# Attention and a quantised feed-forward on one core: both ends of the attention part reordered

### What is the reference?

```python
h  = layernorm(x)                                  # no affine part
q  = (h @ Wq)            -> 16 heads of 32
kv = (context @ Wkv)     -> k, v, 16 heads of 32
a  = softmax1(where(mask, -max, q k^T / sqrt(32))) # one extra zero logit
x  = x + (a v) @ Wproj + bproj

def quant_act(x):                                  # 8 bits, scale from a quantile
    amax = maximum(quantile(abs(x), 0.995), 1e-5)
    return clip(round(x * 127 / amax), -128, 127) * amax / 127
def quant_w(w):                                    # ternary, scale from the mean
    gamma = mean(abs(w)) + 1e-5
    return clip(round(w / gamma), -1, 1) * gamma

h   = layernorm(x) * ln_g + ln_b
h   = gelu(quant_act(h) @ quant_w(w1))             # 512 -> 2048
out = x + quant_act(h) @ quant_w(w2)               # 2048 -> 512
```

### What was edited?

Start. Group 0's rows are stacked by engines: ScalarE copies the first band of keys and queries, VectorE the low parts, GpSimd the second band of keys; of group 0 the sync queue keeps only the third band of queries. The low half of the transposed input comes straight from PSUM on VectorE, so the fp32 copy of it falls away. The Q projection goes chunk by chunk with the keys' banks; the scores for the maxima go by head halves instead of by tiles. The keys of batch 1 and the values are made later, inside group 0. Four quarters of the weights have a place each, and all eight sums follow group 0's queries; x of groups 4 to 7 is loaded behind them. Statistics of tiles 4 to 7 stand inside the row maxima.

End. The guesses begin inside the last group on ScalarE, and their counts stand between its projections on TensorE; the last piece of weights is evacuated behind them. In the last group VectorE's normalising of three tiles of group 6 moves behind the four head outputs. The selection's chain is shorter: no count over all candidates, fewer steps in a round, and the minimum above the threshold is found beside the flag.

```diff
 # sync queue
-            load_x0(1)
-            load_x0(2)
-            ...
-            stack_k(0)
+            load_x0(1)
+            def stack_q_first():
+                for c in range(CC):
+                    sp.wait_ge(S["act_q"], c + 1)
+                    for i in range(HPC):
+                        sp.dma_start(qst[2 * D:3 * D, HPC * c + i, :], qT_h[D * i:D * (i + 1), c, :])\
+                            .then_inc(S["qst_in0" if c < 2 else "qst_in"], 16)
...
-            stack_q(0, first=True)
-            for g in range(3, GROUPS - 2):
-                load_x0(g)
+            stack_q_first()
+            load_x0(2)
             sp.dma_start(wp_raw, wproj.rearrange("(k p) n -> p k n", p=P)).then_inc(S["ld_wp"], 16)
+            load_x0(3)
+            stack_max(0)
             stack_k(1)
-            stack_max(0)
 # GpSimd
-            transpose_low(0)
-            ...
-            mask_and_bias(0, first=True)
+            nc.gpsimd.tensor_copy(mask_bv[:, :, 0:KEYS], mask_uv[:, 0:GT, :]).then_inc(S["pool_mask"], 1)
+            ...
+            for i in range(HPC):
+                pool.wait_ge(S["pool_zero"], 5 + i)
+                nc.gpsimd.tensor_copy(kst[D:2 * D, 0, i:HEADS:HPC, 0:KEYS], kT_h[0][D * i:D * (i + 1), :, :])\
+                    .then_inc(S["pool_zero"], 1)
             ...
             normalise(1)
+            pool.wait_ge(S["ld_bc"], 64)
+            bias(0, first=True)
 # ScalarE
             def load_quarter(n):
-                if n >= 2:
-                    act.wait_ge(S["act_sum"], n - 1)
+                if n >= 4:
+                    act.wait_ge(S["act_sum"], n - 3)
...
+            def evacuate_q_first():
+                def high(c):
+                    act.wait_ge(S["pe_q"], c + 1)
+                    nc.scalar.activation(qT_h[:, c, :], bank[c], ACT.Copy, scale=1.0 / WSCALE).then_inc(S["act_q"], 1)
+                def rows(c):
+                    act.wait_ge(S["act_q"], c + 1)
+                    for i in range(HPC):
+                        nc.scalar.copy(qst[0:D, HPC * c + i, :], qT_h[D * i:D * (i + 1), c, :]).then_inc(S["act_qst"], 1)
+                for c in range(2):
+                    high(c)
+                    rows(c)
+                high(2)
+                high(3)
+                ...
+                rows(2)
+                rows(3)
+            def guess_count():
+                smp.wait()
+                nc.scalar.activation(junk3[:, 0:SAMPLE], cand1[:, 0:SAMPLE], ACT.Sign, bias=c_neg, accum_out=cnt_s)\
+                    .then_inc(S["smp_cnt"], 1)
 ...
                 if not last:
                     evacuate_q(g + 1, lambda: reciprocal(g, CC - 1))
                 else:
+                    guess_start()
+                    guess_count()
                     reciprocal(g, CC - 1)
-            normalise_first()
             act.wait_ge(S["ld_wq"], 16)
             nc.scalar.activation(wq_h, wq_raw, ACT.Copy, scale=WSCALE).then_inc(S["act_wq"], 1)
+            normalise_first()
+            for t in range(GT):
+                act.wait_ge(S["pe_xt"], t + 1)
+                nc.scalar.copy(xnT_h[:, :, t * P:(t + 1) * P], bank[X_BANK0[t]].rearrange("p (k n) -> p k n", k=CC))\
+                    .then_inc(S["act_xh"], 1)
 ...
+            load_quarter(0)
+            act.wait_ge(S["dve_kT"], CC)
+            for i in range(HPC):
+                nc.scalar.copy(kst[0:D, 0, i:HEADS:HPC, 0:KEYS], kT_h[0][D * i:D * (i + 1), :, :])\
+                    .then_inc(S["act_qst"], 1)
+            for n in range(1, 4):
+                load_quarter(n)
 ...
-            load_quarter(0)
-            load_quarter(1)
-            ...
-            abs_sums(0, 2)
-            evacuate_q(0)
-            abs_sums(2, 8)
+            evacuate_q_first()
+            abs_sums()
             act.wait_ge(S["ld_wp"], 16)
             nc.scalar.activation(wp_h, wp_raw, ACT.Copy, scale=WSCALE).then_inc(S["act_wp"], 1)
+            for b in range(BATCH):
+                act.wait_ge(S["pe_v"], b + 2)
+                nc.scalar.copy(vmain[:, b, :], bank[V_MAIN[b]]).then_inc(S["act_v"], 1)
 ...
             group(GROUPS - 1, last=True)
-            for w in range(2):
-                evacuate_piece(GROUPS - 1, w, w)
             for i in range(GUESSES):
-                smp.wait()
-                nc.scalar.activation(junk3[:, 0:SAMPLE], cand1[:, 0:SAMPLE], ACT.Sign, bias=c_neg, accum_out=cnt_s)\
-                    .then_inc(S["smp_cnt"], 1)
                 act.wait_ge(S["smp_tot"], i + 2)
                 ...
+                if i + 1 < GUESSES:
+                    guess_count()
+            for w in range(2):
+                evacuate_piece(GROUPS - 1, w, w)
 # VectorE
+            for t in range(GT):
+                dve.wait_ge(S["act_xh"], t + 1)
+                cols = slice(t * P, (t + 1) * P)
+                tt(xnT_l[:, :, cols], bank[X_BANK0[t]].rearrange("p (k n) -> p k n", k=CC), xnT_h[:, :, cols],
+                   ALU.subtract).then_inc(S["xn_low"], 1)
             split_k(0)
-            ln_first(c0, GT, 2 * GT).then_inc(S["dve_lnrest"], 1)
+            for i in range(HPC):
+                copy(kst[2 * D:3 * D, 0, i:HEADS:HPC, 0:KEYS], kT_l[0][D * i:D * (i + 1), :, :])\
+                    .then_inc(S["dve_ones"], 1)
 ...
             # in row_maxima
+                    if first and k == 2:
+                        ch.wait()
+                        ln_first(ch, GT, GT, GT).then_inc(S["dve_lnrest"], 1)
+                    t, cp, quad = max_unit(k, first)
 ...
             # in turn
-                    if not first:
+                    if not first and not (last and c):
                         h_tile(ch, g - 1, c)
+                if last:
+                    for t in range(1, GT):
+                        h_tile(ch, g - 1, t)
 ...
             # selection, in a round
-                ch.link(ts(c_idx, c_idx, -1.0, c_add, ALU.add, ALU.mult))
-                ch.link(tt(c_D, c_D, c_idx, ALU.add))
-                if r + 1 < ROUNDS:
-                    ch.link(ts(c_add, c_add, 1.0 / 32, None, ALU.mult))
-                    ch.link(ts(thr, iota, c_add, c_D, ALU.mult, ALU.add))
+                ch.link(stt(c_D, c_idx, step, c_Dm, ALU.mult, ALU.add))
+                if r + 1 < ROUNDS:
+                    ch.link(ts(thr, iota, finer, c_D, ALU.mult, ALU.add))
 ...
-            ch.mark(ts(junk1, cand1, c_t, None, ALU.is_gt, ALU.add, accum_out=c_ncnt))
+            ch.mark(ts(cnt_s, d8[:, 7:8], c_D, None, ALU.is_gt))
 ...
             dve.sem_inc(S["dve_flag1"], 1)
+            dve.wait_ge(S["pe_min"], 1)
+            nc.vector.tensor_reduce(row_min[0:1, 0:1], bank[6][0:1, 0:P], AX, ALU.min).then_inc(S["dve_min"], 1)
+            dve.wait_ge(S["pe_min"], 2)
+            scale_of(ch, bank[6][:, P:P + 1])
 # TensorE
+            def project_q_first():
+                for c in range(CC):
+                    pe.wait_ge(S["dve_kT"], c + 1)
+                    for n, (w, xt) in enumerate(((wq_h, xnT_h), (wq_l, xnT_h), (wq_h, xnT_l))):
+                        ...
+            def guess(first, end):
+                for i in range(first, end):
+                    pe.wait_ge(S["smp_cnt"], i + 2)
+                    pe.wait_ge(S["smp_step"], 3 * i + 2)
+                    mm(bank[7][:, 0:1], ones_h, cnt_s, start=True, stop=True).then_inc(S["smp_tot"], 1)
 ...
             # in group: first
                 if first:
-                    pe.wait_ge(S["dve_max"], 2 * GT)
-                    values_rest()
+                    pe.wait_ge(S["dve_max"], 2 * GT - 1)
+                    keys(1)
+                    pe.wait_ge(ld_wkv[1], 16)
 ...
                 if first:
+                    values_rest()
                     values_main(0)
-                    pe.wait_ge(S["dve_mt"], 1)
                     values_main(1)
 ...
             # in group: last
+                if last:
+                    guess(0, 4)
 ...
                 project(g, 0)
+                if last:
+                    guess(4, 5)
                 project(g, 1)
+                if last:
+                    guess(5, 6)
 ...
             project(GROUPS - 1, 2)
+            guess(6, 7)
             project(GROUPS - 1, 3)
+            guess(7, GUESSES)
             for w in range(2):
                 transpose_piece(GROUPS - 1, w, w)
```

More of the change, by code:

```diff
@@ L234, in build @@
         piece_T = piece_t[:, 0:PIECE].bitcast(bf16)
+        kT_h, kT_l = [[at.bitcast(fp16).rearrange("p (c m) -> p c m", c=CC) for at in (
+            late_t[:, 2 * n:2 * n + n2 // 4],
+            late_t[:, n2 // 4:n2 // 2] if n == 0 else piece_t[:, 3 * PIECE - n2 // 4:3 * PIECE])] for n in (0, n2 // 4)]
         ctx_bv = piece_t[:, 0:2 * C].rearrange("p (b c) -> p b c", b=2)
         ctxT = piece_t[:, 2 * C:2 * C + CC * BATCH * KEYS].rearrange("p (k b m) -> p k b m", k=CC, b=BATCH)
-        quarters = [xs_t[:, QTR * (GROUPS - 2 + n % 2):QTR * (GROUPS - 1 + n % 2)] for n in range(8)]
```

(135 more changed lines are left out.)

190 lines of the change are left out of this document (95 added, 95 removed).

### What did one profiled run look like?

One profiled execution on the slowest core, in us unless ns is written; L12 is line 12 of the kernel. 1 busy time (PEld: TensorE's weight loads), 2 busy tenths in 40 slices (PEclk: granted clock), 3 DMA queues, 4 the chain that ended last, 5 costly groups with the idle time before them and its releaser, 6 DMA issues.

```text
span 987.1 us, 15153 instructions
## 1 busy us (share of the span) xinstructions
PE 803.7 (81%) x4755; PEld 381.2 (39%) x4787; DVE 801.0 (81%) x1921; ACT 548.7 (56%) x719; POOL 325.4 (33%) x241
## 2 busy tenths in 40 slices
PE   5749989999999999999999971169999300999998
PEld 4433343353443533524435221034444100555554
DVE  6858766789889888898897767659999887788885
ACT  4634435527535365264443516248777566888884
POOL 1602395295583873946826161000000000000000
PEclk9869998999999999999999995569999755899999
DMA  9894011310312113103121115026773001569992
GB/s 337 231 365 133 21 29 44 98 31 27 112 44 74 38 44 102 54 12 99 44 82 30 45 64 234 0 85 270 293 293 121 0 1 44 222 199 363 362 363 109
DMA packets 56695, 126.48 MB, mean 128 GB/s; under 512 B 13725, under 2 KB 27165, under 8 KB 51409
## 3 DMA queue, kind: packets, MB, share of 16 engines
q1 hardware_dynamic: 53152, 113.05, 32.8%
q10 hardware_dynamic: 3505, 12.95, 3.6%
HBM read 69.58 MB, written 46.14 MB: 117 GB/s over the span
## 4 chain that ended last, share of the span: by engine, by line
PE 44%; DVE 33%; SPq 7%; issue 6%; ACT 4%; DMA 2%; POOL 2%; DVEq 0%; ACTq 0%; POOLq 0%
PE quad L1706 11%; DVE mid L1234 9%; DVE m_max L959 5%; SPq L373 5%; PE quad L1490 5%; PE quad L1404 4%; DVE piece L1263 4%; PE quad L1696 3%; PE quad L1470 2%; PE quad L1475 2%; PE quad L1467 2%; PE quad L1479 2%; PE quad L1431 2%; SPq L349 2%; PE quad L1455 2%
## 5 line engine op out<-in xcount | busy, mean ns | idle before, releaser
L630 ACT ACTIVATE wmix<-quad 128x512 f32<-128x512 f32 x160 | 81.8, 609 | 152.3 <-PE quad L1455 152.3
L1706 PE MATMUL quad<-wmix,piece 128*128 128x512 bf16 x496 | 113.7, 383 | 1.0 <-issue 0.2
L1646 PE MATMUL quad<-wmix,stage 128*128 128x512 bf16 x512 | 113.2, 382 | 1.3 <-ACT stage L744 1.3
L959 DVE TENSOR_REDUCE m_max<-quad 128x8 f32<-128x1240 f32 x64 | 90.0, 1448 | 12.2 <-PE quad L1436 12.2
L522 POOL TENSOR_TENSOR stage<-late,stage 128x512 f16<-128x512 f32 x32 | 46.7, 1460 | 156.5 <-DVE stage L982 156.5
L1404 PE MATMUL quad<-wmix,stage 128*128 128x512 f16 x384 | 90.6, 392 | 6.6 <-POOL stage L522 5.7
L1490 PE MATMUL quad<-stage,wmix 128*128 128x512 f16 x384 | 87.7, 386 | 5.3 <-POOL stage L515 5.3
L1646 PEld LDWEIGHTS quad<-wmix,stage 128*128 (+1 forms) x512 | 50.2, 99 | 61.0 <-issue 3.3
L1706 PEld LDWEIGHTS quad<-wmix,piece 128*128 128x128 bf16 x512 | 49.3, 99 | 54.4 <-issue 2.4
L818 ACT COPY piece<-quad 128x2048 bf16<-128x2048 bf16 x32 | 59.6, 1863 | 16.9 <-PE quad L1696 16.6
L1431 PE MATMUL quad<-mask_b,mats 128*128 128x310 bf16 x256 | 46.8, 306 | 25.9 <-DMA qst<-stage 15.8
(11 more groups left out here) (272 smaller groups left out, 1764.6 us busy)
## 6 DMA issues: line engine op xcount, KB each, us to landing
stage<-z_spill SPq DMA_DIRECT2D x24, 1024.0 KB, 7.7
z_spill<-qst SPq DMA_DIRECT2D x24, 512.0 KB, 2.8
z_spill<-piece SPq DMA_DIRECT2D x18, 512.0 KB, 2.6
xs<-in_w ACTq DMA_DIRECT2D x8, 1024.0 KB, 8.2
piece<-in_w SPq DMA_DIRECT2D x16, 512.0 KB, 4.2
x_spill<-xs SPq DMA_DIRECT2D x8, 1024.0 KB, 3.9
qst<-x_spill SPq DMA_DIRECT2D x32, 256.0 KB, 7.7
out<-qst SPq DMA_DIRECT2D x32, 256.0 KB, 7.4
```

The source lines that it names most:

```text
L630: nc.scalar.activation(PT[:, c % 2, i, :], bank[i], ACT.Exp, scale=SCALE)\
L959: nc.vector.tensor_reduce(m_maxv[:, k // 2, :, 2 * (k % 2):2 * (k % 2) + 2], src.rearrange("p i (c m) -> p i c m", c=2), AX, ALU.max)\
L1646: last = mm(dst[:, n * GW:(n + 1) * GW], hqT[:, k, bass.ds(P * t, P)], w1T[:, k, j:j + per_bank, :], start=k == 0, stop=k == CC - 1)
L1706: last = mm(bank[4 + k % 4], q2T[:, k % 2, j, :], w2T[:, j // JP, j % JP, :], start=j == 0, stop=j == JT - 1)
```

### What were the times without the change?

| | |
|---|---|
| time, median of 3 runs | 987.57 us (986.21 to 989.02) |
| the profiled execution | 988.93 us |
| its span in the profile | 987.1 us |
| mean granted clock of TensorE | 0.915 |
| TensorE (PE) busy | 803.7 us, 81% |
| VectorE (DVE) busy | 801.0 us, 81% |
| ScalarE (ACT) busy | 548.7 us, 56% |
| GpSimd (POOL) busy | 325.4 us, 33% |
| 25 to 50, 50 to 75 us: TensorE busy; granted clock | 18.3 us, 12.2 us; 0.85, 0.67 |
| 150 to 520 us: TensorE busy; granted clock | 353.5 us; 0.99 |
| 600 to 625, 625 to 652 us: TensorE busy; granted clock | 2.2 us, 4.9 us; 0.50, 0.50 |

### What did the forecast say?

The prediction saw the critical path shortened at two places, group 0's small stores and the end, where VectorE becomes the limit. Terms of -12, -8.5 and -5 us were summed to -25 us, giving 962 us, range 954 to 974 us.

### What happened to the run time?

Faster: a run takes 2.8% less time than it did.

The changed kernel takes 960.41 us (median of 4 runs, 957.09 to 962.62) against 988.26 us before; the ratio is 0.9716 (95% interval 0.9692 to 0.9739). The prediction was 962 us, in a range of 954 to 974 us. The profiled execution took 960.62 us, its span is 958.6 us.

The account below looks back on a forecast made before the run.

Parts of the forecast that it names:

- The start, forecast -12 us: Group 0: two thirds of the small stores go to three engines, 16 us off, some 4 us back, net -12 us.
- Its price for them: Group 0, sync queue: 12 stores of keys and 24 of queries issued at about 0.6 us each, last landing at 60.4 us.
- Its step that 16 us go: Group 0: stacking ends at 42 to 45 us on ScalarE and VectorE instead of 60.4 us, 16 us off.
- The step that some 4 us come back: Group 0: LayerNorm statistics of four tiles between the reductions and the small values matmul behind them cost some 4 us.
- The guesses, forecast -8.5 us: Last group: guesses inside it end near 600 us, VectorE becomes the limit, selection starts near 613 instead of 621.7 us.
- The delay: Last group: projections alternate with guesses, so the last sum (591.0 us) may come 1 to 2 us later.
- The selection, forecast -5 us: Selection: loses one full pass of 1.28 us, about a dozen links of 0.15 to 0.2 us; minimum beside the flag.
- The way to come out slower: Groups 1 to 7: TensorE clock 0.92 instead of 0.99 adds 27 us, kernel 990 us; chance of slower 0.07.

### Why was the prediction right?

The main cause of the 28 us, and the largest part that a run isolates, is that group 0's scores no longer wait for 36 small stores from one queue. With the same bands of keys and queries stored by the sync queue again, and everything else changed, the kernel took 970.5 instead of 960.4 us: the copies by three engines are worth 10.1 us. The whole start is worth 14.7 us (975.1 us with the end changed alone, 960.4 us with both), and the whole end 13.6 us (975.1 us against 988.8 us of the kernel before, measured beside it).

**The start, forecast -12 us, measured -14.7 us.** The forecast named the right chain: the keys of group 0 split at 23.3 us, then 36 small stores in a row, the last landing at 60.4 us. Its price for them, about 0.6 us each, left out that the first alone held the queue for 8.84 us and another for 1.68 us; at 0.64 us from one store to the next and 5.1 us for the landing, the row would have ended near 51 us. Its step that 16 us go, because ScalarE and VectorE finish stacking at 42 to 45 us, was mis-sized: the scores start at 38.9 us, 21.9 us earlier than before. The engines finished somewhat sooner, ScalarE's copies at 41.0 and VectorE's at 37.8 us, and the forecast counted the stacking of all heads, while the scores now go by head halves and start on the first half. For that half both engines were ready by 33.1 us; what the scores waited for was the last of the eight stores that the sync queue keeps for it, which landed at 38.7 us.

The step that some 4 us come back, for LayerNorm's statistics and a matmul of the values, was too small, and it named the wrong matmuls. From the first score matmul to the first transposed one group 0 takes 32.0 instead of 25.6 us, 6.4 us more. The reductions, with LayerNorm's small operations between them, hold TensorE 2.2 us longer, and the keys of batch 1 take 4.5 us behind them; the kernel before made these keys while TensorE waited for the stores. The values stood behind the reductions in both kernels, and there the changed one is 0.3 us shorter. The two errors, 5.9 us and 2.4 us, partly cancel, which is luck.

**What else the start holds.** With the bands by the queue, loading 1 MB of x ahead of the stores cost 4.5 us, and issuing the weight quarters and bias rows some microseconds earlier another 2 to 5 us. With all of that put back the scores still started 5.5 us earlier than in the kernel before, but 33.2 instead of 25.6 us then passed until the first transposed score matmul, and the kernel with its new end took 977.0 us, no less than the 975.1 us with the old start. Seen at the first score matmul of group 1, the start gains 15.1 us: 11.0 us by the copies, 3.4 us by the load of x, 3.1 us by ScalarE's loads, and 2.4 us are lost by all the rest. So it is the copies and the order of the loads that carry the start. The earlier Q projection, the order by head halves and the later keys and values gain nothing together while the queue stores the bands. No run takes them apart, and none shows how much of the copies' 10.1 us would remain without the earlier Q projection, which in the changed kernel begins 4.9 us sooner (23.1 instead of 27.9 us).

**The guesses, forecast -8.5 us, measured -7.6 us.** The forecast was that VectorE becomes the limit when the guesses move inside the last group, and that alternating with the projections delays the last sum by 1 to 2 us. Counted from group 7's first reduction, the selection starts after 85.4 instead of 93.0 us (0.8 us of this by VectorE's new order), and VectorE's idle time in front of it fell from 9.74 to 0.03 us, so the mechanism was right. The delay was a little mis-sized: the last sum comes 2.4 us later (64.8 instead of 62.4 us after that reduction), because TensorE works in order and takes four guesses first, the last at 563.9 us, though GpSimd had the operands of the projections ready at 561.6 us. With the guesses put back behind the last group the kernel took 965.6 us, 5.2 us more, and its profile showed the wait again, 9.78 us.

**The selection, forecast -5 us, measured -5.0 us.** From its first instruction to the feed-forward it takes 21.7 instead of 26.6 us; a round takes 2.25 instead of 2.63 us. Up to the end of the fourth and last round that makes 1.1 us; the other 3.9 us lie behind it, where the count over all candidates fell away and the minimum is found beside the flag. No run changed the selection alone.

**The way to come out slower did not happen.** It was a lower granted clock in groups 1 to 7. The windows view after, over 370 us of groups 1 to 6 (window; duration; busy us of PE, PEld, DVE, ACT, POOL with counts; clock; DMA share; GB/s), shows the full clock:

```profile
138.00:508.00 370.00, 354.70 (x2073) 150.44 (x2072) 313.55 (x602) 185.40 (x329) 222.98 (x153) 1.00 0.19 62
```

TensorE is busy for 354.7 us, against 353.5 us in as long a stretch before (150 to 520 us), at a clock of 1.00 against 0.99.

The sum came out 2 us from the measured time because the terms acted on separate stretches of one chain: what was saved in front of group 1 was still saved at the end of the span, and the feed-forward took 338.9 against 338.8 us. Two errors of size went opposite ways, the start better by 2.7 us than forecast, the guesses worse by 0.9 us.

### What carries over to other kernels?

A row of small stores from one queue is a serial chain: multiply their number by the issue time, add one landing, and compare with the same copies split over engines that idle at that moment. That sum is a floor: here it gives 28 us (36 times 0.64 us and 5.1 us), and the row took 37 us, because single issues were held. After the split, ask again what the next step waits for: here it was the eight stores left on the queue, not the engines' copies. Look also at what the wait had been hiding: the keys of batch 1 cost nothing while TensorE waited, and 4.5 us once it did not. When a wait is hidden by putting it inside other work of an engine that runs in order, price the wait that this engine now takes itself: four guesses ahead of the projections held them for 2.4 us, though one such matmul takes 0.18 us. And a saving in front of a chain survives only if nothing behind it turns into the new limit, so look up when the next engine is done, as VectorE here at 611.7 us, before counting a hidden wait in full.

### What did the runs show of the hardware?

A VectorE copy of 32 x 512 fp16 took 283 ns in the changed kernel, all 16 times. In the kernel before, the same copy took 283 to 1,387 ns, median 1,015 ns. Two rows of VectorE's timeline there show four slow and four faster ones; GpSimd worked on 512-column operands from 35.7 to 49.5 us and then stopped.

```profile
40.44 3.73 DVE L1070 COPY qst<-stage 32x512 f16<-32x512 f16 x4
...
49.25 1.30 DVE L1070 COPY qst<-stage 32x512 f16<-32x512 f16 x4
```

In the changed kernel GpSimd's normalising starts at 47.6 us, behind VectorE's copies (28.2 to 37.8 us). The Trainium skill ("SBUF — State Buffer", section "Who interferes with whom") says that VectorE in its two-port modes, which a copy can enter, shares a port pair with GpSimd, and that the loser waits for the other's whole instruction. The trace agrees as far as it goes: slow copies beside a busy GpSimd, 283 ns without it.

In these runs large loads ahead of small stores went with a longer issue of the stores, on either queue: twelve stores of keys took 11.0 us to issue with the loads behind, 12.3 us with 1 MB more ahead on the same queue, and 14.7 us with ScalarE's loads earlier too, one trace each. In the two traces with the old start they took 17.1 us. The Trainium skill ("DMA: Bandwidth & Descriptors", section "Rules for kernel authors") says that the queues all run on the same 16 engines and interleave; that earlier loads on ScalarE's queue went with 2.4 us more for the sync queue's stores is in line with it.
